# Shared feed-forward of a vision tower layer: where the result meets the residual

## The chip, the cores and the metric

One core of a Trainium2 chip. The metric is the device time of one launch in microseconds (us), the median of several runs. The engines are TensorE (PE in the rows; PEld is its loading of weights), VectorE (DVE), ScalarE (ACT), GpSimd (POOL) and SyncE (SP), which issues most transfers.

## The reference, cut to what matters

Three stages over 4096 tokens (16 sequences of 256) of width 512: a state-space kernel that makes `h`, attention, and a feed-forward with 32 routed experts and a shared part:

```python
h = ssm(x, ...)                              # (16, 256, 512)
h = h + attention(layernorm(h), ...)
x = layernorm(h)
topk_idx, topk_w = router(x, router_w, e_bias)   # 4 of 32 experts, group-limited
# tokens go to slots, 160 for each expert
out = scatter_add(experts(x[slots]) * slots_w)
shared = silu(x @ shared_gate.T) * (x @ shared_up.T) @ shared_down.T
return h + out + shared
```

## The kernel before, in words

Four programs run one after the other on each engine's queue: `state_space`, `attention`, `feed_forward` and `experts`. The change lies in `feed_forward`, which takes the tokens in `NBLK` = 8 blocks `n` of 512 (four tiles `q` of 128). For each block it computes the shared part, and the router, whose result is a slot number for each token and choice. Each product is made of three matmuls of high and low halves (`wh`, `wl`, `xh`, `xl`, `hh`, `hl`).

Every engine's instructions are in a fixed order written out by hand, with semaphores between engines. For one block:

- TensorE: eight groups of 12 matmuls for gate and up (`pg`, `pu`, L1026); transposes of the next block's normalised rows (`turn_x`, banks `tp`, L1037); the output groups `py` for q = 0 to 3, 12 matmuls each (L1127), the second half of the transposes after q = 0, the next block's `logits` (L1026, output `tp`) ahead of q = 3; then `count(n)` (L1094 to L1098, it waits for `chosen_ready` and for the bank that `keep_logits` frees) and `scores(n + 1)` (L1053). Then the next block's gate begins.
- ScalarE: silu (`sg`, L1174) and rounding (`hh`, L1177); then for each q the copy of `py` into the buffer `ys` (L1186), which has two halves and waits for `ys_free`. `raise_x` (L1137, `xh`) stands ahead of the copies of q = 0 and 1, and `keep_logits` (L1142, `lgT`) behind the copy of q = 2. `squash` (L1149, `score`) comes last.
- VectorE: `hidden` (`hf`, L1328), `lower_h` (`hl`, L1332), the whole of the router (`pick_groups`, `pick_expert`, `weigh`, `give_slots`), the statistics and the normalising of the next block, and `lower_x` (`xl`, L1219), which frees the `tp` banks for `logits`. `weigh` writes `chosenb` (L1293) and gives `chosen_ready`.
- GpSimd: `deviate(n + 1)` (L983), then `scatter(n - 1)`, 16 indirect transfers of rows to `slot_rows` (L994), and behind it in the same queue the four additions of block n, `hres <- ys + hres` (L1020). Block 7 has none: there VectorE adds at its queue's end (L1378).
- SyncE: loads the residual rows `hres` (one buffer for all blocks, L956), loads `xn` for block n + 2 when `scatter(n - 1)` has landed, and stores `hres` to `out` (L962) when all four additions are done. After block 1's store it also issues the twelve loads of the first experts' weights (L1420 to L1427), and then the `hres` load of block 2.

The expert stage begins when block 7's scatter has landed (`xg`, L1412; first transposes `px`, L1488).

Of the kernel before, what the change touches and what calls it, by code (L numbers as in the profile page):

```python
# [6 lines left out]
F32 = mybir.dt.float32  # L7
# [4 lines left out]
ALU = mybir.AluOpType  # L12
ACT = mybir.ActivationFunctionType
AX = mybir.AxisListType

P = 128
# [9 lines left out]
NG = D // P  # L26
# [12 lines left out]
TQ = 4  # L39
# [851 lines left out]
def feed_forward(nc, sem, tensors, banks, links, h2_dram, rw_in, bias_in, ident, tri_in, ones_in, iota_in, shared_w,  # L891
                 slot_rows, out, moe):

    (w, wh, wl, xn, hres, xh, xl, sg, hf, ys, rw, rwh, rwl, bias, tri, ones, iota, stat, mv, vare, half, rstd, lgT, score, sc,
     ga, gs, gpick, gmask, gcand, best, cand, oh, picked, chosenb, place, carry, wsel, wsum, slotf, slots, tok, hh, hl, bare) = tensors
    tp, pg, pu, py = banks
    s_full, exp_done, pta_free, pj_free, h2_stored = links
# [5 lines left out]
    tp_full, tp_free, xh_ready = two("tp_full"), two("tp_free"), sem("xh_ready")  # L903
    lgT_ready, score_ready, chosen_ready = sem("lgT_ready"), sem("score_ready"), sem("chosen_ready")
    gu_full, sg_ready, h_ready, hf_ready, hh_ready = two("gu_full"), two("sg_ready"), sem("h_ready"), two("hf_ready"), sem("hh_ready")
    py_full, py_free, ys_free = two("py_full"), two("py_free"), two("ys_free")
    slots_ready, slots_out, out_stored = sem("slots_ready"), two("slots_out"), sem("out_stored")
    bare_set, rows_cleared = sem("bare_set"), sem("rows_cleared")
    CLEARED = NE * CAP // P // 8
# [39 lines left out]
    def sp_program(sp):  # L949
        rows = out.rearrange("(t p) d -> p t d", p=P)  # L950

        for n in range(1, RX):
            load_x(sp, n)
        for n in range(NBLK):
            sp.wait_ge(out_stored, n * 16)
            sp.dma_start(hres[:], block_of(hrows, n)).then_inc(hres_in, 16)  # L956
            if n and n + 2 < NBLK:
                sp.wait_ge(slots_out[(n - 1) % 2], ((n - 1) // 2 + 1) * PER_BLOCK_OUT)
                load_x(sp, n + 2)
            for u in range(2):  # L960
                sp.wait_ge(ys_free[u], n * 2 + 2)
            sp.dma_start(block_of(rows, n), hres[:]).then_inc(out_stored, 16)  # L962
            if n == 1:
                moe.sp_head(sp)

    def pool_program(pool):
        g = nc.gpsimd

        def round_weights(k):
            pool.wait_ge(w_in[k], 16)  # L970
            g.tensor_copy(wh[:, k].rearrange("p c d -> p (c d)"), w[:, k]).then_inc(wh_done, 1)

        round_weights(0)
        round_weights(1)
        pool.wait_ge(s_full, ROOM)
        g.memset(half[:], -0.5).then_inc(pool_set, 1)
        g.iota(tok[:], [[P, NT]], base=0, channel_multiplier=1).then_inc(pool_set, 1)
        pool.wait_ge(pool_set, 2)
        moe.pool_consts(pool)

        def deviate(n):
            pool.wait_ge(mv_ready, n + 1)
            g.tensor_tensor(rstd[:], vare[:], half[:], ALU.pow).then_inc(rstd_ready, 1)  # L983

        def scatter(n):

            if n == 0:
                pool.wait_ge(rows_cleared, 8 * 16)
            pool.wait_ge(tok_set, n + 1 + min(n + 1, RX))
            pool.wait_ge(wt_ready, n + 1)  # L990
            pool.wait_ge(slots_ready, n + 1)
            for q in range(TQ):
                for k in range(TOPK):
                    g.indirect_dma_start(  # L994
                        slot_rows[:, :], bass.IndirectOffsetOnAxis(slots[:, n % 2, q, k:k + 1].bitcast(U32), 0),
                        xn[n % RX][:, q].rearrange("p c d -> p (c d)"), None, bounds_check=NE * CAP - 1, oob_is_err=False).then_inc(slots_out[n % 2], 16)

        def name_tokens(n):
            if n >= RX:
                pool.wait_ge(x_in[n % RX], (n // RX + 1) * TQ * 16)  # L1000
            g.tensor_copy(xn[n % RX][:, :, 0, MTOK], tok[:, n * TQ:n * TQ + TQ]).then_inc(tok_set, 1)
            if n < RX:
                g.memset(xn[n][:, :, :, MWT + TOPK:QW], 0.0).then_inc(tok_set, 1)

        deviate(0)
        round_weights(2)
        for n in range(NBLK):
            if n + 1 < NBLK:
                deviate(n + 1)
            name_tokens(n)  # L1010
            if n:
                scatter(n - 1)
            if n == NBLK - 1:
                scatter(n)
                break
            pool.wait_ge(hres_in, n * 16 + 16)
            for q in range(TQ):
                u = q % 2
                pool.wait_ge(py_free[u], n * 2 + (q // 2 + 1))
                g.tensor_tensor(hres[:, q], ys[:, u], hres[:, q], ALU.add).then_inc(ys_free[u], 1)  # L1020

    def exact(dst, terms):

# [109 lines left out]
    def raise_x(act, n, cs):  # L1133
        for c in cs:
            b, before = tp_use(f"x{c}", n)
            act.wait_ge(tp_full[b], before + 1)
            nc.scalar.activation(xh[:, c, :], tp[b][:], ACT.Copy).then_inc(xh_ready, 1)  # L1137

    def keep_logits(act, n):
        b, before = tp_use("lg", n)  # L1140
        act.wait_ge(tp_full[b], before + 1)
        nc.scalar.activation(lgT[:], tp[b][0:NE, :], ACT.Copy).then_inc(lgT_ready, 1)  # L1142
        act.wait_ge(lgT_ready, n + 1)
        act.sem_inc(tp_free[b], 1)
# [20 lines left out]
    def act_program(act):  # L1165
        A = nc.scalar.activation
        act_after(act)
        for n in range(NBLK):
            more = n + 1 < NBLK
            for f in range(NG):  # L1170
                u = f % 2
                act.wait_ge(hf_ready[u], n * 2 + f // 2)
                act.wait_ge(gu_full[u], n * 2 + (f // 2 + 1))
                A(sg[:, u], pg[u][:], ACT.Silu).then_inc(sg_ready[u], 1)  # L1174

                act.wait_ge(hf_ready[u], n * 2 + (f // 2 + 1))
                A(hh[:, f], hf[:, u], ACT.Copy).then_inc(hh_ready, 1)  # L1177
                if n == 0 and f == 0:
                    squash(act, 0)
            for q in range(TQ):  # L1180
                u = q % 2
                if q < 2 and more:
                    raise_x(act, n + 1, (2 * q, 2 * q + 1))
                act.wait_ge(ys_free[u], n * 2 + q // 2)
                act.wait_ge(py_full[u], n * 2 + (q // 2 + 1))
                A(ys[:, u], py[u][:], ACT.Copy).then_inc(py_free[u], 1)  # L1186
                if q == 2 and more:
                    keep_logits(act, n + 1)
            if more:
                squash(act, n + 1)  # L1190

# [83 lines left out]
    def dve_program(dve):  # L1275
# [30 lines left out]
        def give_slots(n):  # L1306
# [14 lines left out]
                dve.wait_ge(slots_out[n % 2], n // 2 * PER_BLOCK_OUT)  # L1321
            v.tensor_copy(slots[:, n % 2], slotf[:]).then_inc(slots_ready, 1)

        def hidden(n, f):
            u = f % 2
            dve.wait_ge(sg_ready[u], n * 2 + (f // 2 + 1))

            v.tensor_tensor(hf[:, u], pu[u][:], sg[:, u], ALU.mult).then_inc(hf_ready[u], 1)  # L1328
# [5 lines left out]
        for n in range(NBLK):  # L1334
# [31 lines left out]
            if more:  # L1366
                lower_x(dve, n + 1, (0, 1))
                pick_expert(n, 1)
                pick_expert(n, 2)
                lower_x(dve, n + 1, (2, 3))  # L1370
                pick_expert(n, 3)
                weigh(n)
                give_slots(n)
        dve.wait_ge(hres_in, NBLK * 16)
        for q in range(TQ):
            u = q % 2
            dve.wait_ge(py_free[u], (NBLK - 1) * 2 + (q // 2 + 1))
            v.tensor_tensor(hres[:, q], ys[:, u], hres[:, q], ALU.add).then_inc(ys_free[u], 1)  # L1378

    stage = Stage()  # L1380
    stage.sp_weights, stage.lower_w, stage.pool_bare, stage.sp_clear = sp_weights, lower_w, pool_bare, sp_clear
# [225 lines left out]
def build(nc, c_in, params, wqkvo, rope_tab, ident_in, identb_in, mask_in, rw_in, bias_in,  # L1607
# [5 lines left out]
    with ExitStack() as ctx:  # L1613
# [43 lines left out]
             ("oh", [P, TOPK, TQ, NE], F32), ("picked", [P, TQ, TOPK, NE], F32), ("chosenb", [P, TQ, NE], BF16),  # L1657
             ("place", [P, TQ, NE], F32), ("carry", [P, NE], F32), ("wsel", [P, TQ, TOPK], F32), ("wsum", [P, TQ], F32),
             ("slotf", [P, TQ, TOPK], F32), ("slots", [P, 2, TQ, TOPK], I32), ("tok", [P, NT], I32), ("step", [P, 2], F32), ("quarter", [P, 2], F32),
             ("sg", [P, 2, TB], F32), ("hf", [P, 2, TB], F32), ("ys", [P, 2, D], F32), ("xn21", [P, TQ, QP, QW], F32),  # L1660
             ("hres2", [P, TQ, D], F32), ("xn22", [P, TQ, QP, QW], F32), ("hh", [P, NG, TB], F32R), ("hl", [P, NG, TB], F32R),
             ("wg", [P, R, NG, DI], F32), ("wu", [P, R, NG, DI], F32), ("wd", [P, R, NI, D], F32),
             ("weight", [P, NE, 2], F32), ("dest", [P, NE, 2], I32), ("share_", [P, 2, 2, TOPK], F32), ("tokf", [P, 2, 2], F32)])
        (xn20, xh2, xl2, rw, rwh, rwl, bias, tri, ones2, iota, stat2, mv2, vare2, half2, rstd2, lgT, score, sc, ga, gs, gpick,
         gmask, gcand, best, cand, oh_, picked, chosenb, place, carry, wsel, wsum, slotf, slots, tok, step, quarter, sg, hf, ys, xn21, hres2,
         xn22, hh, hl, wg, wu, wd, weight, dest, share_, tokf) = later

        def banks(*plan):
            with ExitStack() as own:
# [13 lines left out]
        links = (sem("s_full"), sem("exp_done"), sem("pta_free"), [sem(f"pj_free{i}") for i in range(2)], sem("h2_stored"))  # L1683
        moe = experts(nc, sem, (wg, wu, wd, *wd_split, weight, dest, share_, tokf, step, quarter, *late),
                      (ebanks[0:2], [eg0, eg1], [eu0, eu1], ebanks[6:]), gate_in, up_in, down_in, ident, slot_rows, out)
        ffn = feed_forward(nc, sem, (stage_s[0], ws[1], ws[0], (xn20, xn21, xn22), hres2, xh2, xl2, sg, hf, ys, rw, rwh, rwl, bias,
                                     tri, ones2, iota, stat2, mv2, vare2, half2, rstd2, lgT, score, sc, ga, gs, gpick, gmask,
                                     gcand, best, cand, oh_, picked, chosenb, place, carry, wsel, wsum, slotf, slots, tok,
                                     hh, hl, attn_tensors[-1]),
# [101 lines left out]
```

## Time and profile before

| what | value |
|---|---|
| median of 3 runs | 1483.64 us (1477.4 to 1488.49) |
| profiled execution, its own time | 1472.49 us |
| its span, first to last instruction | 1470.7 us |
| mean granted TensorE clock | 0.964 |
| busy: TensorE, VectorE, ScalarE, GpSimd | 1267.2, 1049.0, 683.7, 464.0 us |

The span lies 1.8 us under the profiled execution's own time. All rows below are of this one execution, and their times count from its first instruction. The feed-forward stage takes about 855 to 1195 us of it.

### The profile page before, as it was taken

To read this page: it belongs to the slowest core of one execution; us is meant where nothing else is said; L and a number is where in the kernel's file an instruction comes from. 1 tells how busy PE (TensorE), PEld (TensorE's weight loads), DVE (VectorE), ACT (ScalarE), POOL (GpSimd) and SP (SyncE) were. 2 spreads that over 40 slices of the span, in tenths; PEclk is the share of its full clock that TensorE was granted. 3 is DMA by queue.
4 is the path that set the end of the run, shared out by engine and by line. 5 is a ranking of instruction groups with operands and counts; after the bars stand their busy time and mean duration, and the time that the engine had idled before them with its cause. 6 is when DMAs were issued, how large, how long until landed. Compare 5 with 4: busy or idle time off the path is not lost.

```text
span 1470.7 us, 25043 instructions
## 1 busy us (share of the span) xinstructions
PE 1267.2 (86%) x8800; PEld 1030.3 (70%) x8800; DVE 1049.0 (71%) x2812; ACT 683.7 (46%) x2024; POOL 464.0 (32%) x479
## 2 busy tenths in 40 slices
PE   0776499999999999999999589999999849999891
PEld 0665377777777777777777467777777648899780
DVE  8885578887778788787877658998989714444440
ACT  1994256656565665565655433333333213333230
POOL 2994211010111111011112102556666533434344
PEclk9999799999999999999999799999999979999995
DMA  4354444444555543334445231662221138898853
GB/s 154 73 116 94 115 144 123 138 136 140 170 170 166 160 115 105 99 96 119 130 115 157 92 100 61 250 223 83 80 79 44 60 109 259 292 291 282 286 141 40
DMA packets 125341, 206.16 MB, mean 140 GB/s; under 512 B 27761, under 2 KB 67057, under 8 KB 124320
## 3 DMA queue, kind: packets, MB, share of 16 engines
q1 hardware_dynamic: 96176, 167.65, 37.0%
q0 software_dynamic: 27760, 35.85, 9.4%
q8 instruction: 71, 1.16, 0.3%
q10 hardware_dynamic: 1280, 1.05, 0.3%
q14 instruction: 54, 0.44, 0.1%
HBM read 106.00 MB, written 85.20 MB: 130 GB/s over the span
## 4 chain that ended last, share of the span: by engine, by line
PE 52%; DVE 13%; ACT 11%; issue 10%; POOL 7%; DMA 6%; SPq 2%; ACTq 0%; POOLq 0%; DVEq 0%
PE pj L748 15%; PE pj L759 6%; POOL slot_rows L994 5%; PE peg L1500 4%; DMA out_h<-yr,dest 4%; PE peu L1500 4%; PE pta L816 3%; PE pg L1026 3%; PE pu L1026 3%; ACT turned L152 3%; ACT scaled L151 2%; DVE p L653 2%; PE pey L1512 2%; DVE tl L593 2%; PE s L800 2%
## 5 line engine op out<-in xcount | busy, mean ns | idle before, releaser
L481 POOL DMA_DIRECT2D stack<-tl x128 | 63.6, 503 | 358.8 <-DVE tl L593 355.9
L748 PE MATMUL pj<-wh_qkv,xh 128*128 128x512 f32 x384 | 160.4, 418 | 17.2 <-DVE tl L593 9.2
L748 PE MATMUL pj<-wh_qkv,xl 128*128 128x512 f32 x384 | 151.5, 395 | 0.0
L748 PE MATMUL pj<-wl_qkv,xh 128*128 128x512 f32 x384 | 151.0, 393 | 0.0
L994 POOL DMA_INDIRECT slot_rows<-xn,slots x128 | 128.9, 1007 | 49.4 <-issue 38.7
L653 DVE TENSOR_SCALAR p<-p,rden 128x128 f32<-128x128 f32 (+1 forms) x512 | 136.6, 320 | 6.8
L515 ACT ACTIVATE p<-s,nbias 128x128 f32<-128x128 f32 x256 | 90.4, 369 | 98.3 <-DVE nbias L643 98.3
L332 PE MATMUL psk<-q,cw 64*64 64x128 f32 x1024 | 65.8, 279 | 61.2 <-DVE q L285 61.2
L1578 DVE COPY xTe<-px 128x512 f32<-128x512 f32 x32 | 22.1, 692 | 127.0 <-PE px L1489 127.0
L332 PEld LDWEIGHTS psk<-q,cw 64*64 64x64 f32 x1024 | 59.0, 136 | 67.7 <-POOLq L317 45.8
L748 PEld LDWEIGHTS pj<-wh_qkv,xh 128*128 128x128 f32 x384 | 72.8, 190 | 40.6 <-DVE tl L593 15.6
L1466 POOL DMA_INDIRECT out_h<-ym,dest x32 | 50.7, 1584 | 158.2 <-DMA out_h<-yr,dest 125.0
L816 PE MATMUL pta<-ident,p 128*128 128x128 f32 x512 | 79.8, 279 | 17.2 <-DVE p L653 17.2
L748 PEld LDWEIGHTS pj<-wh_qkv,xl 128*128 128x128 f32 x384 | 72.6, 189 | 16.9
L816 PEld LDWEIGHTS pta<-ident,p 128*128 128x128 f32 x512 | 61.6, 143 | 30.4 <-DVE p L653 24.4
L1500 PE MATMUL peg<-xTe,wg 128*128 128x160 f32 x512 | 80.1, 310 | 2.1 <-DVE xTe L1579 2.1
L543 ACT ACTIVATE pt<-ptb 128x512 f32<-128x512 f32 x64 | 38.1, 596 | 94.0 <-PE ptb L816 94.0
L748 PEld LDWEIGHTS pj<-wl_qkv,xh 128*128 128x128 f32 x384 | 73.1, 190 | 12.5
L545 ACT ACTIVATE pt<-pta 128x512 f32<-128x512 f32 x128 | 76.8, 600 | 8.7 <-PE pta L816 7.8
L1500 PEld LDWEIGHTS peg<-xTe,wg 128*128 128x128 f32 x512 | 72.3, 194 | 8.9 <-issue 6.1
L1500 PE MATMUL peu<-xTe,wu 128*128 128x160 f32 x512 | 74.8, 299 | 0.0
L1500 PEld LDWEIGHTS peu<-xTe,wu 128*128 128x128 f32 x512 | 71.3, 190 | 0.0
(232 smaller groups left out, 3594.9 us busy)
## 6 DMA issues: line engine op xcount, KB each, us to landing
stack<-th SPq DMA_DIRECT2D x252, 128.0 KB, 3.8
stack<-tl POOLq DMA_DIRECT2D x128, 128.0 KB, 3.7
wg<-in_gate SPq DMA_DIRECT2D x32, 512.0 KB, 4.2
wu<-in_up SPq DMA_DIRECT2D x32, 512.0 KB, 5.1
wd<-in_down SPq DMA_DIRECT2D x32, 512.0 KB, 6.3
slot_rows<-bare SPq DMA_DIRECT2D x8, 1440.0 KB, 7.1
xg<-slot_rows SPq DMA_DIRECT2D x32, 288.0 KB, 2.8
hres<-h_dram SPq DMA_DIRECT2D x16, 512.0 KB, 4.8
```

The lines of the kernel that those rows point to most:

```text
L332: last = nc.tensor.matmul(psk[n % 2][rows, m, :], w[rows, i % 3, r, j].rearrange("p a c -> p (a c)"), q[rows, i % 3, r, j], start=(r == 0) ...
L481: g.dma_start(stack[t.other][part * DH:(part + 1) * DH, k, h].bitcast(F32), tl[h * DH:(h + 1) * DH, k].bitcast(F32)).then_inc(low_stacked, 16)
L515: last = A(dst, src, ACT.Exp, bias=nbias[:, u, h:h + 1], accum_out=den[:, u, h:h + 1])
L545: A(dst, pta[:], ACT.Copy).then_inc(pta_free, 1)
L653: last = v.tensor_scalar(p[:, h], p[:, h], rden[:, u, h:h + 1], None, ALU.mult)
L748: last = mm(dst, a, b, start=(m == 0), stop=(m == len(parts) - 1))
L759: last = mm(pj[u][:], x_, y, start=(m == 0), stop=(m == len(parts) - 1))
L816: last = nc.tensor.transpose(dst[:, h, :], src[:, h, :], ident[:])
L994: g.indirect_dma_start(slot_rows[:, :], bass.IndirectOffsetOnAxis(slots[:, n % 2, q, k:k + 1].bitcast(U32), 0), xn[n % RX][:, q].rearrange ...
L1026: last = nc.tensor.matmul(dst, a, b, start=(m == 0), stop=(m == len(parts) - 1))
L1466: g.indirect_dma_start(out[:, :], bass.IndirectOffsetOnAxis(dest[:, e, 0:1].bitcast(U32), 0), ym[:, k, :], None, bounds_check=T - 1, oob_i ...
L1500: last = mm(dst[:, k, :], w[:, e % R, c, k * P:(k + 1) * P], xT[:, u, c, :], start=(c == 0), stop=(c == NG - 1))
```

## The change

For all blocks, `hres[q] <- py[q] + hres[q]` is done by VectorE in one instruction that reads the PSUM bank `py` itself and then gives `py_free`. ScalarE's copy into `ys`, the buffer `ys`, the semaphores `ys_free` and GpSimd's four additions for each block are gone. SyncE's store waits for `py_free`. VectorE's four additions stand in its queue at set places: behind `pick_expert(n, 1)`, behind `lower_x` of (2, 3), behind `pick_expert(n, 3)` and behind `weigh`. In block 7 they stand at the end, as before. ScalarE's queue then holds `raise_x` of all four, `keep_logits` and `squash` in a row.

```diff
@@ sp_program
             for u in range(2):
-                sp.wait_ge(ys_free[u], n * 2 + 2)
+                sp.wait_ge(py_free[u], n * 2 + 2)
             sp.dma_start(block_of(rows, n), hres[:]).then_inc(out_stored, 16)
@@ pool_program
             if n == NBLK - 1:
                 scatter(n)
-                break
-            pool.wait_ge(hres_in, n * 16 + 16)
-            for q in range(TQ):
-                u = q % 2
-                pool.wait_ge(py_free[u], n * 2 + (q // 2 + 1))
-                g.tensor_tensor(hres[:, q], ys[:, u], hres[:, q], ALU.add).then_inc(ys_free[u], 1)
@@ act_program
-            for q in range(TQ):
-                u = q % 2
-                if q < 2 and more:
-                    raise_x(act, n + 1, (2 * q, 2 * q + 1))
-                act.wait_ge(ys_free[u], n * 2 + q // 2)
-                act.wait_ge(py_full[u], n * 2 + (q // 2 + 1))
-                A(ys[:, u], py[u][:], ACT.Copy).then_inc(py_free[u], 1)
-                if q == 2 and more:
-                    keep_logits(act, n + 1)
+            if more:
+                raise_x(act, n + 1, range(NG))
+                keep_logits(act, n + 1)
             if more:
                 squash(act, n + 1)
@@ dve_program
+        def add_out(n, q):
+            u = q % 2
+            dve.wait_ge(hres_in, n * 16 + 16)
+            dve.wait_ge(py_full[u], n * 2 + (q // 2 + 1))
+            v.tensor_tensor(hres[:, q], py[u][:], hres[:, q], ALU.add).then_inc(py_free[u], 1)
...
             if more:
                 lower_x(dve, n + 1, (0, 1))
                 pick_expert(n, 1)
+                add_out(n, 0)
                 pick_expert(n, 2)
                 lower_x(dve, n + 1, (2, 3))
+                add_out(n, 1)
                 pick_expert(n, 3)
+                add_out(n, 2)
                 weigh(n)
+                add_out(n, 3)
                 give_slots(n)
-        dve.wait_ge(hres_in, NBLK * 16)
-        for q in range(TQ):
-            u = q % 2
-            dve.wait_ge(py_free[u], (NBLK - 1) * 2 + (q // 2 + 1))
-            v.tensor_tensor(hres[:, q], ys[:, u], hres[:, q], ALU.add).then_inc(ys_free[u], 1)
+            else:
+                for q in range(TQ):
+                    add_out(n, q)
```

## Rows read from the trace of the kernel before

**Rows 1.** Busy time by engine in one block (start:end, length, busy, clock, DMA share, GB/s)
```profile
977.49:1016.75 39.26, 38.40 (x185) 30.23 (x184) 35.32 (x101) 12.57 (x20) 22.55 (x23) 1.00 0.28 91
```
**Rows 2.** Chain of work, end of block 2 (start, length, what)
```profile
976.50 0.97 POOL slot_rows L994
977.49 1.33 POOL hres L1020
...
979.43 0.48 ACT lgT L1142
```
**Rows 3.** Order of time, TensorE, ends of blocks 0, 2, 3 (start, length, instruction, idle before)
```profile
901.15 0.40 PE L1127 MATMUL py<-wh_shared,hl 128*128 128x512 f32 x1
902.11 0.50 PE L1026 MATMUL pg<-xh,wh_shared 128*128 128x512 f32 x1
...
978.84 0.39 PE L1127 MATMUL py<-wh_shared,hl 128*128 128x512 f32 x1
980.09 0.25 PE L1094 MATMUL tp<-chosenb,ones 128*128 128x32 bf16 x4 [0.86 <-ACTq L1144]
980.79 0.50 PE L1026 MATMUL pg<-xh,wh_shared 128*128 128x512 f32 x1
...
1018.37 0.39 PE L1127 MATMUL py<-wh_shared,hl 128*128 128x512 f32 x1
1019.58 0.50 PE L1026 MATMUL pg<-xh,wh_shared 128*128 128x512 f32 x1
```
**Rows 4.** Order of time, GpSimd and VectorE, ends of blocks 2 and 3
```profile
977.49 5.00 POOL L1020 TENSOR_TENSOR hres<-ys,hres 128x512 f32<-128x512 f32 x4
```
```profile
977.01 5.52 DVE L1300 TENSOR_SCALAR xn<-wsel 128x16 f32<-128x16 f32 x1
...
1021.80 0.18 DVE L1300 TENSOR_SCALAR xn<-wsel 128x16 f32<-128x16 f32 x1
```
**Rows 5.** Tiles and lines by themselves (ns min/median/max, first and last start)
```profile
L1378 DVE TENSOR_TENSOR hres<-ys,hres x4: 692/693/753, 1173.0 to 1181.0; 128x512 f32<-128x512 f32 x4
```
```profile
L1219 DVE TENSOR_TENSOR xl<-tp,xh x32: 675/680/691, 846.8 to 1129.2; 128x512 fp32r<-128x512 f32 x32
```
**Rows 6.** Order of time, VectorE, end of block 0
```profile
889.77 0.94 DVE L1232 TENSOR_TENSOR oh<-iota,xn 128x128 f32<-128x128 f32 x1
...
892.90 1.38 DVE L1284 SCALAR_TENSOR_TENSOR sc<-oh,sc 128x128 f32<-128x128 f32 x1
...
894.41 1.28 DVE L1219 TENSOR_TENSOR xl<-tp,xh 128x512 fp32r<-128x512 f32 x2
```
**Rows 7.** Order of time, TensorE in the output groups of blocks 0 and 3
```profile
894.48 0.40 PE L1127 MATMUL py<-wh_shared,hl 128*128 128x512 f32 x1
895.83 0.39 PE L1026 MATMUL tp<-xh,rwh 128*32 128x512 f32 x1 [0.95 <-DVE xl L1219]
...
1010.25 0.40 PE L1127 MATMUL py<-wh_shared,hh 128*128 128x512 f32 x1
...
1013.04 0.40 PE L1026 MATMUL tp<-xh,rwh 128*32 128x512 f32 x1
```
**Rows 8.** Order of time, VectorE, in the second half of block 3
```profile
1008.64 0.28 DVE L1194 TENSOR_TENSOR picked<-oh,score 128x128 f32<-128x128 f32 x1
...
1010.99 1.28 DVE L1219 TENSOR_TENSOR xl<-tp,xh 128x512 fp32r<-128x512 f32 x2
...
1015.51 0.28 DVE L1293 TENSOR_TENSOR chosenb<-cand 128x128 bf16<-128x128 f32 x1
```
**Rows 9.** SyncE's issue of block 2's residual load, then DMA share in a stretch (columns as in 1)
```profile
952.22 0.43 SPq L956 DMA_DIRECT2D hres<-h_dram  x1
```
```profile
968.00:973.00 5.00, 5.00 (x23) 4.03 (x22) 4.69 (x15) 1.46 (x3) 3.78 (x5) 1.00 0.13 44
```
**Rows 10.** Chain of work, block 7
```profile
1149.08 0.61 ACT sg L1174
...
1197.75 1.09 PE px L1488 x4
```

More of the change, by code:

```diff
@@ L892, in feed_forward @@
                  slot_rows, out, moe):
-    (w, wh, wl, xn, hres, xh, xl, sg, hf, ys, rw, rwh, rwl, bias, tri, ones, iota, stat, mv, vare, half, rstd, lgT, score, sc,
+    (w, wh, wl, xn, hres, xh, xl, sg, hf, rw, rwh, rwl, bias, tri, ones, iota, stat, mv, vare, half, rstd, lgT, score, sc,
      ga, gs, gpick, gmask, gcand, best, cand, oh, picked, chosenb, place, carry, wsel, wsum, slotf, slots, tok, hh, hl, bare) = tensors
@@ L905, in feed_forward @@
     gu_full, sg_ready, h_ready, hf_ready, hh_ready = two("gu_full"), two("sg_ready"), sem("h_ready"), two("hf_ready"), sem("hh_ready")
-    py_full, py_free, ys_free = two("py_full"), two("py_free"), two("ys_free")
+    py_full, py_free = two("py_full"), two("py_free")
     slots_ready, slots_out, out_stored = sem("slots_ready"), two("slots_out"), sem("out_stored")
@@ L1659, in build @@
              ("slotf", [P, TQ, TOPK], F32), ("slots", [P, 2, TQ, TOPK], I32), ("tok", [P, NT], I32), ("step", [P, 2], F32), ("quarter", [P, 2], F32),
-             ("sg", [P, 2, TB], F32), ("hf", [P, 2, TB], F32), ("ys", [P, 2, D], F32), ("xn21", [P, TQ, QP, QW], F32),
+             ("sg", [P, 2, TB], F32), ("hf", [P, 2, TB], F32), ("xn21", [P, TQ, QP, QW], F32),
              ("hres2", [P, TQ, D], F32), ("xn22", [P, TQ, QP, QW], F32), ("hh", [P, NG, TB], F32R), ("hl", [P, NG, TB], F32R),
@@ L1664, in build @@
         (xn20, xh2, xl2, rw, rwh, rwl, bias, tri, ones2, iota, stat2, mv2, vare2, half2, rstd2, lgT, score, sc, ga, gs, gpick,
-         gmask, gcand, best, cand, oh_, picked, chosenb, place, carry, wsel, wsum, slotf, slots, tok, step, quarter, sg, hf, ys, xn21, hres2,
+         gmask, gcand, best, cand, oh_, picked, chosenb, place, carry, wsel, wsum, slotf, slots, tok, step, quarter, sg, hf, xn21, hres2,
          xn22, hh, hl, wg, wu, wd, weight, dest, share_, tokf) = later
@@ L1685, in build @@
                       (ebanks[0:2], [eg0, eg1], [eu0, eu1], ebanks[6:]), gate_in, up_in, down_in, ident, slot_rows, out)
-        ffn = feed_forward(nc, sem, (stage_s[0], ws[1], ws[0], (xn20, xn21, xn22), hres2, xh2, xl2, sg, hf, ys, rw, rwh, rwl, bias,
+        ffn = feed_forward(nc, sem, (stage_s[0], ws[1], ws[0], (xn20, xn21, xn22), hres2, xh2, xl2, sg, hf, rw, rwh, rwl, bias,
                                      tri, ones2, iota, stat2, mv2, vare2, half2, rstd2, lgT, score, sc, ga, gs, gpick, gmask,
```

## The prediction

> **What bounds the kernel now.** The stage of the change is read first by its busy times. In one block TensorE works for 38.40 us of 39.26, VectorE 35.32, GpSimd 22.55, ScalarE 12.57 [rows 1]: TensorE is the bound of the stage, and a block can shrink by hardly more than what TensorE waits. The second view is the chain of work. At the end of block 2 it runs from GpSimd's last indirect transfer to its first addition of block 2, then ScalarE's copies, then ScalarE's `lgT` [rows 2]. The additions stand behind 16 transfers in GpSimd's queue; the copy of q = 2 waits for the addition that frees `ys`; `keep_logits` stands behind that copy, and `count` waits for the bank that it frees. The third view, TensorE in order of time, tells what this costs: the reader should compare how long TensorE takes from the start of its last `py` matmul to the start of the next gate group. At the end of block 0, where GpSimd had no transfers ahead of its additions, it is 902.11 - 901.15 = 0.96 us; at the end of block 2 it is 980.79 - 978.84 = 1.95, with 0.86 us idle put down to ScalarE's release; at the end of block 3 it is 1019.58 - 1018.37 = 1.21 [rows 3]. There are three handovers of the long kind (blocks 2, 4, 6) and three of the middle kind (1, 3, 5); each kind repeats to 0.01 us. The fourth view is what GpSimd's additions do to VectorE: four in a row hold GpSimd for 5.00 us, and in that time a VectorE instruction on 16 elements takes 5.52 us where the same one takes 0.18 a block later [rows 4]. So VectorE loses 5.3 us of each block from 1 to 6, but at a place where nothing on TensorE waits for it: `chosenb` is out by then, and TensorE has 22 us of gate and up ahead.
>
> **The change part by part.**
>
> GpSimd's additions and ScalarE's copies go. Their busy time is worth nothing by itself. What is on the path is the chain of [rows 2]: with it gone, `keep_logits` follows `logits` directly, some 2.5 us before `count` needs the bank. What is late next at that place is `chosenb`, costed below. If the handover falls to the 0.96 us of block 0 [rows 3], the long ones give 0.99 each and the middle ones 0.25: 3 x 0.99 + 3 x 0.25 = 3.7 us.
>
> Block 0 is a case of its own. There the additions come one by one while VectorE picks experts, and stretch two of its instructions to 0.94 and 1.38 us [rows 6] where instructions of that shape take 0.28 to 0.29 [rows 8]: 0.65 + 1.09 = 1.74 us. So `lower_x` ends at 894.41 + 1.28 = 895.69 [rows 6], the logits begin 0.14 later, at 895.83, where by the pace of 0.23 us for a matmul they could have begun at 894.71 [rows 7]. Without the stretch and with one addition of 0.69 put ahead, `lower_x` ends at 894.64 and the logits begin at 894.78: a gain of 1.05 us.
>
> VectorE gets four additions for a block. The trace doesn't show this one with its operand in PSUM and its output over an operand; the nearest rows are the addition from SBUF, 0.69, and the subtraction of the same size that reads a bank of PSUM, 0.68 [rows 5], of which the second in a row costs 0.60 (1.28 for two) [rows 8]. I take 0.65 and keep 0.60 and 0.69 as near ends; as the far end stands GpSimd's 5.00 / 4 = 1.25 us for the same addition [rows 4]. By load it is 4 x 0.65 = 2.6 us on VectorE against 5.3 given back, so in blocks 1 to 6 it comes out 2.7 us less busy. What matters is where each one stands, since the router is a chain in one queue. In block 3 [rows 7, 8]:
> - q = 0 begins at about 1008.9, behind `pick_expert(3, 1)`, two microseconds after its group is complete, and ends at 1009.6. TensorE's q = 2 group, which now waits for that, began at 1010.25; 0.14 of release leaves a slack of 0.5 us. Nothing is lost.
> - `lower_x` of (2, 3) then ends at 1010.99 + 1.28 + 0.65 = 1012.92 instead of 1012.27. The logits began at 1013.04. With the 0.14 us from `lower_x` to the matmul they can begin at 1013.06. The slack is used up; the loss is 0 to 0.1 us in each of six blocks (its ends are additions of 0.60 and 0.69), and I take 0.05 each, 0.3 in all.
> - q = 1 and q = 2 follow, so `chosenb`, which ended at 1015.51 + 0.28 = 1015.79, ends 3 x 0.65 = 1.95 later, at 1017.74. `count` could begin one matmul after 1018.37 [rows 3], at 1018.60. With the release there are some 0.7 us to spare. Nothing is lost.
> - q = 3 stands in front of `give_slots`, which waits for `count` anyway, and its own group is complete just before that.
>
> The Trainium skill, page "VectorE: DVE Perf Modes", section on the TRN2 errata, speaks against reading PSUM here: it gives VectorE 58 cycles and one an element from SBUF but 120 and one an element from PSUM, at 0.96 GHz, so 65 ns more for each addition. The sum by it would lose about 0.06 us more a block at the logits, 0.4 us in all. The two rows above go the other way, 680 ns with a PSUM operand and 692 without [rows 5].
>
> VectorE also takes a wait for the residual rows, in front of the first addition, and behind it stand the rest of the router and `lower_x`, for which TensorE waits. In most blocks the load lands some 30 us early. Block 2 is the exception: its load is issued at 952.22 behind the twelve weight loads, and the DMA engines are saturated until about 967; from 968 to 973 their share is 0.13 [rows 9]. VectorE would come to this wait at about 968. The load itself is issued a little earlier too, since the store ahead of it waits for VectorE's last addition and no longer for GpSimd. I cost it at 0, with 1.5 us once as the other bound.
>
> SyncE's stores come about 1 to 2 us earlier. They queue ahead of `hres` and weight loads that nobody waits for in blocks other than 2. GpSimd's `deviate` and scatter wait for VectorE's statistics, not for the additions, so they stay where they are against TensorE. Block 7: its path is silu of f = 1 at 1149.08, the router on VectorE, the last scatter, and the first expert transposes at 1197.75 [rows 10]. Nothing of the change lies on it; the additions are last in VectorE's queue, as before. It moves as a whole with TensorE's start of the block. The expert stage is untouched.
>
> The sum, against the profiled execution: 3.7 + 1.05 - 0.3 = 4.4 us, so 1472.5 - 4.4 = 1468.1. The profiled execution lies under all three runs; in the same ratio (0.997) the median of 1483.64 becomes 1479.2. I say 1479. With the bounds of the steps (the logits 0 to 0.6, `hres` 0 to 1.5, and what may remain of the 0.25 us in the middle handovers) the gain is 2 to 5 us.
>
> **The rivals.**
> 1. More comes off, since VectorE is 2.7 us ahead in every block and small stalls of TensorE elsewhere close as well. For it: a block spends 39.26 - 38.40 = 0.86 us idle on average over TensorE's busy time [rows 1], and the handover is not all of it in the middle blocks. Against it: the matmuls follow one another at their pace, and VectorE waits for ScalarE's silu at each later step. At most the block falls to 38.1, another 3 us over seven blocks: 8 us, 1476.
> 2. It changes nothing (the change doesn't do what it is for): TensorE's handover is late for another reason than the chain shows, or `chosenb` takes the place of `lgT` to the same moment. For it: the slack of `chosenb` is below a microsecond. Then the time is 1484, less block 0's 1 us.
> 3. Slower: VectorE's queue becomes what TensorE waits for. The mechanism is the additions ahead of `lower_x` and of `chosenb`, and it decides from the point where an addition with its waits takes over 0.65 us at the logits, and over 0.9 at `count` (three of them in 2.7 us). At 1.25 us, the far end, the logits lose 1.25 - 0.63 = 0.6 a block, and `count` comes 3 x 1.25 - 2.67 - 0.6 = 0.5 later still: 1.1 us in each of six blocks and about as much in block 0, 7.7 us against the gain of 4.7, so 3 us slower, 1487. With a wait for `hres` of 1.5 on top, 1488. For it: the slack at the logits is nil by my own count. Against it: both near rows for the cost are under 0.70.
>
> **How the numbers follow.** The forecast (1477 to 1482) has 0.65, rival 1 0.12, rival 2 0.13, rival 3 0.10. All four are within 1% of 1484, which is about what a measurement of this kernel can tell from no change: the three runs of before spread over 0.75%. So the sign of the median is nearly as much a matter of spread as of mechanism. The range takes in rival 3 above and rival 1 below, and that spread: 1470 to 1488. Beyond 1% on either side needs a shift of 15 us, 2 us in each block; TensorE hasn't so much to give, and VectorE would have to double its additions twice. I leave 0.05 for faster and 0.05 for slower.
>
> **What would show it.** Right: all seven handovers of TensorE at about 1.0 us, no idle put down to ScalarE's release at L1094; no VectorE instruction of 5 us; the first logits within 0.1 us of TensorE's pace; blocks of 38.6 to 38.8 us against a mean of 39.26; block 7 and the experts unchanged in length. Wrong: idle time of TensorE ahead of the logits or of `count`, put down to `xl` or `chosenb`; a wait of VectorE for `hres` in block 2; an addition from PSUM of over 0.7 us; or a change of length behind 1195 us, where the change has no work.

## The result and the profile after

The changed kernel takes 1474.68 us (median of 20 runs, 1469.07 to 1486.3) against 1483.74 for the kernel before, measured beside it: ratio 0.995, 95% interval 0.9926 to 0.9975. The forecast was 1479, within 1% and 4.4 us shorter. Measured twice more, the median was 1478.74 and 1478.78 us and the ratio 1.0001 (0.9978 to 1.0024) and 0.9983 (0.9957 to 1.0008). The mean of the three ratios is 0.998, some 3 us.

The profiled execution of the changed kernel is one of its longer ones, so its whole span must not be read against that of before. What can be compared is the stage, from the first logits matmul of block 0 to the first expert transposes (`px`). The gate of a block is its first `pg` matmul; a handover is the time from the start of the last `py` matmul to the start of the next gate. The parts of the stage, in us:

| trace | whole | block 0, to the gate of block 1 | six blocks, gate to gate | block 7, gate to `px` |
|---|---|---|---|---|
| before | 341.20 | 45.56 | 235.70 | 59.94 |
| changed | 335.44 | 44.44 | 231.93 | 59.07 |

First the chain of work of the kernel before, then the changed kernel's span and chain, from their pages.

```profile
PE 52%; DVE 13%; ACT 11%; issue 10%; POOL 7%; DMA 6%; SPq 2%; ACTq 0%; POOLq 0%; DVEq 0%
```

```profile
span 1482.3 us, 24956 instructions
...
PE 60%; DVE 14%; ACT 10%; DMA 7%; issue 5%; POOL 1%; SPq 1%; ACTq 0%; POOLq 0%; DVEq 0%
```

GpSimd's share of the chain is down from 7% to 1%. Next one block of the changed kernel by engine (columns as in [rows 1]).

```profile
982.16:1020.69 38.53, 38.53 (x187) 30.44 (x185) 32.42 (x108) 10.42 (x16) 17.14 (x18) 1.00 0.29 93
```

TensorE is busy for all of 38.53 us. VectorE went from 35.32 to 32.42, as its 5.3 us of being held went and four additions came. Next TensorE in order of time in the changed kernel, at the end of block 3 (TensorE's line numbers are 6 lower than before, those of VectorE's router and `lower_x` 12), and VectorE around the places that the prediction costed.

```profile
1014.18 0.39 PE L1121 MATMUL py<-wh_shared,hl 128*128 128x512 f32 x1
1014.41 0.40 PE L1020 MATMUL tp<-xh,rwh 128*32 128x512 f32 x1
...
1019.74 0.40 PE L1121 MATMUL py<-wh_shared,hl 128*128 128x512 f32 x1
1019.98 0.27 PE L1088 MATMUL tp<-chosenb,ones 128*128 128x32 bf16 x4
```

```profile
1007.00 1.27 DVE L1207 TENSOR_TENSOR xl<-tp,xh 128x512 fp32r<-128x512 f32 x2
...
1010.01 0.28 DVE L1182 TENSOR_TENSOR picked<-oh,score 128x128 f32<-128x128 f32 x1
1010.22 0.68 DVE L1316 TENSOR_TENSOR hres<-py,hres 128x512 f32<-128x512 f32 x1
1010.82 0.28 DVE L1216 TENSOR_REDUCE xn<-sc 128x4 f32<-128x128 f32 x1
...
1012.84 1.28 DVE L1207 TENSOR_TENSOR xl<-tp,xh 128x512 fp32r<-128x512 f32 x2
1014.04 0.68 DVE L1316 TENSOR_TENSOR hres<-py,hres 128x512 f32<-128x512 f32 x1
...
1016.67 0.68 DVE L1316 TENSOR_TENSOR hres<-py,hres 128x512 f32<-128x512 f32 x1
...
1018.39 0.28 DVE L1281 TENSOR_TENSOR chosenb<-cand 128x128 bf16<-128x128 f32 x1
...
1019.41 0.18 DVE L1288 TENSOR_SCALAR xn<-wsel 128x16 f32<-128x16 f32 x1
...
1020.24 0.69 DVE L1316 TENSOR_TENSOR hres<-py,hres 128x512 f32<-128x512 f32 x1 [0.40 <-PE py L1121]
```

`count` begins 0.24 us after the last `py` matmul, with no wait for ScalarE; in [rows 3] it began 1.25 after it in block 2. The instruction on 16 elements that took 5.52 us in [rows 4] takes 0.18. All seven handovers are 0.94 to 0.96 us. The logits follow the matmul before them at TensorE's pace of 0.23 us, in block 0 too, where 0.95 us of idle stood ahead of them [rows 7]. The addition's own row:

```profile
L1316 DVE TENSOR_TENSOR hres<-py,hres x32: 680/683/692, 894.3 to 1179.4; 128x512 f32<-128x512 f32 x32
```

One wait is new, and only in block 4: TensorE's first output group waits for the last `hl`.

```profile
1046.17 0.50 PE L1121 MATMUL py<-wh_shared,hh 128*128 128x512 f32 x1 [0.44 <-DVE hl L1326]
```

That block takes 39.04 us where blocks 3, 5 and 6 take 38.51 to 38.53. ScalarE's silu of the third part starts 17.00 us after the block's gate there and 16.70 to 16.72 after it in the others. The same lateness stands in block 4 of all seven traces whose ScalarE queue has lost the copies, and in none of the other six. Why it comes isn't shown.

### The profile page after: what moved, and what is told of

Same layout as the page of the kernel before. It is cut to its first block, busy times and chain, and to the rows that moved or that the text cites. A ratio compares the mean times of both kernels' runs of the same rounds, so it can differ in the third digit from the quotient of the medians.

```text
span 1482.3 us, 24956 instructions
## 1 busy us (share of the span) xinstructions
PE 1273.1 (86%) x8753; PEld 1036.2 (70%) x8800; DVE 1029.4 (69%) x2840; ACT 666.2 (45%) x1992; POOL 430.5 (29%) x451
## 3 DMA queue, kind: packets, MB, share of 16 engines
q10 hardware_dynamic: 1280, 1.05, 0.3%
## 4 chain that ended last, share of the span: by engine, by line
PE 60%; DVE 14%; ACT 10%; DMA 7%; issue 5%; POOL 1%; SPq 1%; ACTq 0%; POOLq 0%; DVEq 0%
PE pj L748 15%; PE pj L759 6%; DMA out_h<-yr,dest 5%; PE py L1121 5%; PE pg L1020 5%; PE pu L1020 4%; PE peg L1496 4%; PE peu L1496 3%; PE pta L816 3%; DVE p L653 3%; ACT turned L152 2%; ACT scaled L151 2%; PE s L800 2%; DVE tl L593 2%; PE pey L1508 2%
## 5 line engine op out<-in xcount | busy, mean ns | idle before, releaser
L543 ACT ACTIVATE pt<-ptb 128x512 f32<-128x512 f32 x64 | 38.1, 596 | 95.8 <-PE ptb L816 95.8
```

## The experiments

Every kernel here computes the whole reference; those that add work say so. The stage and its parts are in one table at the end of this section.

**changed_again**: the changed kernel, unaltered.

> The changed kernel once more, beside the kernel before. The stage is measured in the trace from the first logits matmul of block 0 to the first expert transposes: 341.2 us before, 335.4 in the first profile of the changed kernel. Theory (a chain of copy, addition and logits broken, nothing else): 335.2 to 335.7 again, all seven handovers at 0.93 to 0.97 us, and the attention and expert stages differ from run to run by more than the change moves, with no side of their own. Rival (the expert stage has slowed or sped up with the change): its length, 273 us before and 286.5 in the first profile of the changed kernel, stays over 280 here. Ratio of times 0.993 to 0.998.

Stage 335.32 us. Ratio 1.0001 (0.9978 to 1.0024), above the expected 0.993 to 0.998. The expert stage took 279.1. The stage repeats to 0.1 us; the end-to-end gain wasn't seen this time.

**logits_first**: the kernel before with two lines of ScalarE's order exchanged.

```diff
@@ act_program
             for q in range(TQ):
                 u = q % 2
...
+                if q == 2 and more:
+                    keep_logits(act, n + 1)
                 act.wait_ge(ys_free[u], n * 2 + q // 2)
                 act.wait_ge(py_full[u], n * 2 + (q // 2 + 1))
                 A(ys[:, u], py[u][:], ACT.Copy).then_inc(py_free[u], 1)
-                if q == 2 and more:
-                    keep_logits(act, n + 1)
```

> The kernel before with one step moved: ScalarE keeps the logits ahead of its copy of q = 2, not behind it. Copies and GpSimd's additions all stay, and so does their hold on VectorE. Theory: the handover was late by the order on ScalarE alone, so all handovers fall to 0.95 us and the stage loses 3.7 us (337.5); block 0's stretched instructions (1.1 us) and block 7's length (59.9) stay. Ratio 0.9975. Rival (VectorE's hold of 5 us is what costs): handovers stay at 1.95 and 1.21, stage 341.

Stage 336.88 us, ratio 0.9986 (0.9957 to 1.0015). In this kernel's order of time GpSimd still adds behind its transfers and ScalarE still waits for it, but behind the logits; TensorE goes on at once (ScalarE, GpSimd, VectorE, TensorE).

```profile
1016.35 0.59 ACT L1142 ACTIVATE lgT<-tp 32x512 f32<-32x512 f32 x1 [4.90 <-PE tp L1026]
1019.24 0.60 ACT L1188 ACTIVATE ys<-py 128x512 f32<-128x512 f32 x1 [2.31 <-POOL hres L1020]
```

```profile
1017.90 5.03 POOL L1020 TENSOR_TENSOR hres<-ys,hres 128x512 f32<-128x512 f32 x4
```

```profile
1017.28 5.74 DVE L1302 COPY xn<-xn 128x108 f32<-128x108 f32 x1
```

```profile
1018.72 0.39 PE L1127 MATMUL py<-wh_shared,hl 128*128 128x512 f32 x1
1018.95 0.27 PE L1094 MATMUL tp<-chosenb,ones 128*128 128x32 bf16 x4
...
1019.66 0.50 PE L1026 MATMUL pg<-xh,wh_shared 128*128 128x512 f32 x1
```

All handovers are 0.94 or 0.95, while VectorE is held as long as ever (5.74 us on one copy). So the order on ScalarE was what made TensorE late at the handovers, and VectorE's hold costs nothing in these six blocks: from the second on they take 38.51 to 38.55 us. The stage loses 4.0 us, a little more than the 3.7 expected. Block 0 keeps its 45.57 us: there the stretch of VectorE's router is on the path.

**vector_adds_from_copy**: half of the change.

```diff
@@ pool_program
...
-            for q in range(TQ):
-                u = q % 2
-                pool.wait_ge(py_free[u], n * 2 + (q // 2 + 1))
-                g.tensor_tensor(hres[:, q], ys[:, u], hres[:, q], ALU.add).then_inc(ys_free[u], 1)
@@ dve_program, called at the places of the changed kernel
+        def add_out(n, q):
+            u = q % 2
+            dve.wait_ge(hres_in, n * 16 + 16)
+            dve.wait_ge(py_free[u], n * 2 + (q // 2 + 1))
+            v.tensor_tensor(hres[:, q], ys[:, u], hres[:, q], ALU.add).then_inc(ys_free[u], 1)
```

> Half of the change: VectorE adds, at the places of the changed kernel, but from ScalarE's copy, which stays with its order and its wait. Theory: GpSimd's place in the chain was the cost, so handovers reach 0.95 to 1.0, and block 0 gains its 1.1 us; the additions in block 7 still read two operands in SBUF, so the last scatter stays stretched and block 7 is 59.9 us, not 59.1. Stage 336.3 to 336.6. Rival (ScalarE's copy costs as well): a handover above 1.2 in every block, stage 338 or more.

Stage 336.71 us, ratio 0.999 (0.9966 to 1.0014). Handovers 0.94 to 0.95, and block 0 gains its 1.1. With the copies and their order in place, it is enough that VectorE adds. Block 7 takes 59.47, not the expected 59.9. Block 2 is 39.98 us long instead of 38.6, by a wait that the prediction had only as a bound (VectorE, then TensorE, block 2):

```profile
971.07 0.69 DVE L1322 TENSOR_TENSOR hres<-ys,hres 128x512 f32<-128x512 f32 x1 [1.40 <-DMA hres<-h_dram]
```

```profile
975.14 0.39 PE L1020 MATMUL tp<-xh,rwh 128*32 128x512 f32 x1 [1.18 <-DVE xl L1213]
```

VectorE waits 1.40 us for the residual rows, behind the weight loads, and TensorE waits 1.18 for `lower_x` behind it. The load was issued at 953.04, 11.6 us after the block's gate, and took 18.0 us to land. In the trace of the changed kernel it was issued at 954.21, 10.7 us after the gate, and took 17.5, so it landed at about 971.7; the addition began at 971.77 and waited for nothing. The margin was 0.1 us there and in the second trace, and 0.4 in the third.

**additions_doubled**: four more additions in each of blocks 0 to 6 of the changed kernel.

```diff
@@ add_out
+            if n + 1 < NBLK:
+                v.tensor_tensor(ys[:, u], py[u][:], hres[:, q], ALU.add)
             v.tensor_tensor(hres[:, q], py[u][:], hres[:, q], ALU.add).then_inc(py_free[u], 1)
```

> The changed kernel with a second addition of the same form into a spare buffer ahead of each in blocks 0 to 6, so four more of 0.6 us a block on VectorE. Theory by slacks read from the changed kernel's trace (0.15 us at the logits, 1.2 at count): logits late by 0.45, count by a further 0.2, so 0.65 us in each of seven blocks, 4.5 us on the stage, 340. By the slacks of the prediction (none at the logits, 0.7 at count): 0.6 and 0.5, 7.5 us, 343. Rival (VectorE has room, additions cost nothing wherever they stand): 335.5.

Stage 339.27 us: 3.8 longer than the changed kernel's, 0.55 us in each block. Ratio 1.0006 (0.9986 to 1.0027) to the kernel before. In each block TensorE waits at the logits (this is block 2):

```profile
978.22 0.39 PE L1121 MATMUL py<-wh_shared,hl 128*128 128x512 f32 x1
978.87 0.40 PE L1020 MATMUL tp<-xh,rwh 128*32 128x512 f32 x1 [0.26 <-DVE xl L1207]
```

The logits begin 0.65 us after the matmul before them instead of 0.23, so 0.42 late (0.45 was expected from the slack of 0.15), and the handover is 1.04 instead of 0.95. That is the place that the prediction's third rival named, with more slack than it had reckoned.

**before_again**: the kernel before against itself.

> The kernel before against itself, for what the measurement tells from nothing, and for a second trace of it. Ratio 0.998 to 1.002 with the interval holding 1. Stage (first logits matmul of block 0 to first expert transposes) 341.0 to 341.5 us as in the first trace, with handovers of 0.96, 1.20 and 1.95 in turn; the stages around it differ by several us. Rival (the stage itself varies by as much as the change gives): 336 to 346.

Ratio 0.9987 (0.9947 to 1.0027). Stage 340.46 us, below the expected 341.0: blocks 0 to 6 together are as in the first trace to 0.05 us (one by one to 0.12), block 7 is 59.25 instead of 59.94.

**first_add_late**: one addition moved by 4 us in VectorE's queue.

```diff
@@ dve_program
                 pick_expert(n, 1)
-                add_out(n, 0)
                 pick_expert(n, 2)
                 lower_x(dve, n + 1, (2, 3))
+                add_out(n, 0)
                 add_out(n, 1)
```

> The changed kernel with VectorE's addition of q = 0 moved behind lower_x of (2, 3), where q = 1 follows it. TensorE's group of q = 2 waits for it. Theory (one queue in order, the place is the price): the addition ends 4.0 us later than in the changed kernel, the group begins 2.8 us late in each of seven blocks, 19.5 us on the stage, 355; ratio 1.010, slower than the kernel before. Rival (the wait is made up behind it, since the logits and count had room): under 8 us, 343.

1501.4 us, ratio 1.0154 (1.0109 to 1.02): slower than the kernel before. Stage 357.91, 22.5 more than the changed kernel's, where 19.5 were expected. A block takes 41.4 us instead of 38.6, as expected, but two of the seven, blocks 0 and 3, take 1.5 more. TensorE in block 3 shows it, with the busy times of blocks 3 and 4 below (columns as in [rows 1]):

```profile
1027.31 0.50 PE L1121 MATMUL py<-wh_shared,hh 128*128 128x512 f32 x1 [2.52 <-DVE hres L1316]
...
1028.95 0.63 PE L1121 MATMUL py<-wh_shared,hh 128*128 128x512 f32 x1
1029.37 0.63 PE L1121 MATMUL py<-wl_shared,hh 128*128 128x512 f32 x1
```

```profile
995.15:1038.02 42.87, 40.35 (x187) 31.35 (x185) 32.61 (x108) 10.42 (x16) 17.18 (x18) 0.96 0.29 91
1038.02:1079.82 41.80, 38.83 (x186) 30.36 (x184) 32.83 (x108) 10.42 (x16) 17.50 (x18) 1.00 0.24 78
```

Soon behind the idle 2.5 us, matmuls follow at 0.42 us instead of 0.23: the granted clock is 0.50 from 1028.8 to 1032.0. Over that block it is 0.96, over the next 1.00. Block 0 has such a stretch too (0.97 over the block).

**last_router_first**: VectorE's queue of block 7 in the changed kernel.

```diff
+        def last_block(n):
+            score_groups(dve, n)
+            pick_groups(dve, [0, 1, 2])
+            hidden(n, 0)
+            keep_groups()
+            pick_expert(n, 0)
+            lower_h(n, 0)
+            hidden(n, 1)
+            pick_expert(n, 1)
+            lower_h(n, 1)
+            pick_expert(n, 2)
+            pick_expert(n, 3)
+            weigh(n)
+            hidden(n, 2)
...
```

> The changed kernel with VectorE's queue of block 7 put in another order: all three picks of groups ahead of the first hidden part, the picks of experts between the hidden parts. In the changed kernel VectorE waits 1.85 and 1.36 us for silu inside the router's chain of block 7. Theory (the chain to the last scatter is the router's, and its start is now free of GpSimd's hold): those 3.2 us come off the stage, 332.2, block 7 at 55.9. Rival (TensorE's or ScalarE's next step is late instead): block 7 at 58 or more.

1468.68 us, ratio 0.9938 (0.9907 to 0.997). Stage 331.99, block 7 at 55.65: 3.4 us less. The last `count`'s wait for `chosenb` fell from 5.77 us to 2.33 (the changed kernel, then this one):

```profile
1161.85 0.29 PE L1088 MATMUL tp<-chosenb,ones 128*128 128x32 bf16 x4 [5.77 <-DVE chosenb L1281]
```

```profile
1156.25 0.29 PE L1088 MATMUL tp<-chosenb,ones 128*128 128x32 bf16 x4 [2.33 <-DVE chosenb L1281]
```

**last_block_from_psum**: the kernel before, with the additions of block 7 alone as in the changed kernel. ScalarE's four copies of that block are gone as well, and the last store waits for `py_free`.

```diff
@@ dve_program, block 7
-            dve.wait_ge(py_free[u], (NBLK - 1) * 2 + (q // 2 + 1))
-            v.tensor_tensor(hres[:, q], ys[:, u], hres[:, q], ALU.add).then_inc(ys_free[u], 1)
+            dve.wait_ge(py_full[u], (NBLK - 1) * 2 + (q // 2 + 1))
+            v.tensor_tensor(hres[:, q], py[u][:], hres[:, q], ALU.add).then_inc(py_free[u], 1)
```

> The kernel before with only block 7 changed: its four additions read PSUM, its copies are gone. Theory (VectorE's additions with both operands in SBUF stretch GpSimd's transfers of the last scatter, three of them by 0.87 us together): block 7 falls from 59.94 to 59.1, all else as before, stage 340.4. Rival (block 7's gain in the changed kernel came from its earlier start against the scatter of block 6): 59.9.

Stage 340.55 us, block 7 at 59.27, from a single run. Against the first trace of before that is 0.67 less, against `before_again` nothing; how much the additions cost depends on where they fall, as the last section shows.

**changed_third** and **before_third**: both kernels once more.

> The changed kernel a third time: its ratio was 0.995 in the first measurement and 1.000 in the second, where the stage gives 0.996. Theory (the stage's 5.8 us is all, the rest is spread of the other stages): ratio 0.993 to 0.999, stage 335.3 again, expert stage anywhere between 270 and 285 us. Rival (the expert stage is longer with the change, which eats the gain): ratio at 1.000 again and an expert stage over 279.

> The kernel before, one more trace: stage 340.4 to 341.2 us; its expert stage, 273 and 276 so far, tells whether that stage is really shorter than in the changed kernel (286.5, 279.1). Theory: between 270 and 285 without a side. Rival: under 277 again.

Ratio 0.9983 (0.9957 to 1.0008) for the changed kernel; `before_third` is one more trace without a ratio. Stages 335.50 and 340.84 us. Expert stages 276.9 and 273.6: the rival of `changed_third` (over 279) didn't come, that of `before_third` (under 277 again) did.

**residual_ahead**: on top of last_router_first, the weight loads go behind the `hres` load of block 2.

```diff
@@ sp_program
             sp.dma_start(hres[:], block_of(hrows, n)).then_inc(hres_in, 16)
+            if n == 2:
+                moe.sp_head(sp)
...
-            if n == 1:
-                moe.sp_head(sp)
```

> The kernel with block 7's router first, and SyncE issues the load of block 2's residual rows ahead of the twelve weight loads, not behind them. Theory (in the changed kernel that load lands at the very moment VectorE needs it, 17 us after its issue, and costs nothing): it lands in 4 to 6 us, the stage stays at 332.0, no block changes by more than 0.1 us; ratio 0.992 to 0.995. Rival (the load already costs part of a microsecond in block 2): block 2 shorter by 0.3 or more, 331.6.

1467.43 us, ratio 0.9898 (0.9864 to 0.9932): it beats both kernels. Stage 332.12, so the step itself gave nothing in this trace, as expected: block 2 takes 38.68 us against 38.63. The slowest of the `hres` loads lands in 8.4 us now instead of 16.8; in the expectation it was 4 to 6. The ratio, some 15 us, is beyond the expected 0.992 to 0.995, and the stage gives 8.7 of it. No trace shows where the rest lies: the profiled execution, at 1479.16 us, is the longest of its eight.

| trace | stage | block 0 | six blocks | block 7 | expert stage |
|---|---|---|---|---|---|
| before | 341.20 | 45.56 | 235.70 | 59.94 | 273.0 |
| before_again | 340.46 | 45.55 | 235.66 | 59.25 | 276.0 |
| before_third | 340.84 | 45.56 | 235.78 | 59.50 | 273.6 |
| changed | 335.44 | 44.44 | 231.93 | 59.07 | 286.5 |
| changed_again | 335.32 | 44.44 | 231.84 | 59.04 | 279.1 |
| changed_third | 335.50 | 44.47 | 231.88 | 59.15 | 276.9 |
| logits_first | 336.88 | 45.57 | 231.35 | 59.96 | 277.4 |
| vector_adds_from_copy | 336.71 | 44.48 | 232.76 | 59.47 | 278.7 |
| additions_doubled | 339.27 | 45.01 | 235.18 | 59.08 | 284.4 |
| first_add_late | 357.91 | 48.77 | 250.19 | 58.95 | 277.9 |
| last_router_first | 331.99 | 44.44 | 231.90 | 55.65 | 268.9 |
| last_block_from_psum | 340.55 | 45.56 | 235.72 | 59.27 | 274.1 |
| residual_ahead | 332.12 | 44.49 | 231.85 | 55.78 | 286.8 |

## Why the prediction was right, and where it missed

The range, the side of 1% and the mechanism at the handovers held; several steps missed. By the stage the gain is 5.4 us (means of three traces each, 340.83 and 335.42) against the 4.4 forecast, above the prediction's own bounds of 2 to 5: 3.8 from the six blocks, 1.1 from block 0, 0.5 from block 7. The time itself could decide nothing. The first measurement, 1474.68, lies under the forecast's 1477 to 1482 and nearest to the first rival's 1476; the two later ones, 1478.74 and 1478.78, lie inside. Where a median falls here is as much a matter of spread as of the sum.

**The handovers.** Forecast: from 0.96, 1.2 and 1.95 to 0.96 everywhere, 3.7 us, less 0.3 at the logits. Measured: 0.95 everywhere and 3.83 over six blocks (means of three traces each, 235.71 and 231.88). In the first traces the six handovers fall from 9.46 us together to 5.69, by 3.77, which is all that the six blocks lose. `logits_first` shows the cause: the exchange of two steps on ScalarE gives 4.4 us over the same six blocks, more than the whole change, with copies, additions and GpSimd's hold in place. The difference is in two things that the prediction didn't have, and that nearly cancel in the changed kernel. In the traces of before, TensorE begins the output matmuls that need the last `hl` 0.2 us later in blocks 2, 4 and 6 (25.16 to 25.17 us after the gate) than in block 3 (24.96 in the first trace); in the changed kernel it is 25.09 in block 2 and 24.95 in block 6. Block 4, in turn, loses some 0.4 us by the new wait for `hl`. No experiment was made on either.

**The logits.** A step that failed: "The slack is used up; the loss is 0 to 0.1 us". There is no loss. The working put the addition's whole 0.65 us into VectorE's queue. Read from one `lower_x` to the next it was 1010.99 - 1005.62 = 5.37 us before and is 1012.84 - 1007.00 = 5.84 after, so the addition costs the queue 0.47 us though its row says 0.68. The rows show how: the addition starts at 1010.22, before `picked` has ended (1010.01 + 0.28), and the router's next step at 1010.82, before the addition has, while the router's steps that use each other's results start about 0.04 us after the one before has ended. The two more ahead of `chosenb` cost 1.03 together (1018.39 - 1012.84 against 1015.51 - 1010.99 = 4.52 [rows 8]): that of q = 1, right behind `lower_x`, costs 0.60, that of q = 2 the other 0.43. So TensorE has 0.15 us to spare at the logits. From the prediction's slacks, nil there and 0.7 at `count`, `additions_doubled` was to cost 7.5 us, from those of the changed kernel's trace 4.5, and 3.8 came.

**Block 0.** Forecast 1.05 us, measured 1.11. `logits_first` kept the stretch and lost this gain; `vector_adds_from_copy` lost the stretch and had it.

**Block 7.** Forecast: "Nothing of the change lies on it". It gained 0.5 us (59.56 to 59.09, means of three). The prediction looked for dependences and overlooked that VectorE's additions run beside GpSimd's last scatter, which is on the path. The scatter is 0.5 us shorter: 21.63 us from its first transfer to its last on average before, 21.12 after.

**The wait for `hres`.** Costed at 0 with 1.5 us as the other bound. It was 0 in the three traces of the changed kernel and 1.40 in `vector_adds_from_copy`. That bound was real, and the value taken was right by 0.1 to 0.4 us, which is luck. The prediction also has the load landing "some 30 us early" in most blocks; in block 3 of the changed kernel it is 14: issued at 990.44, landed 5.5 later, needed at 1010.22.

**The rivals.** The first (more comes off) is partly what happened: 5.4 us on the stage, with the blocks at 38.5 to 39.0, not 38.1. The second is out by the handovers. The third names the right place, as `additions_doubled` and `first_add_late` show: 4 us more of delay for one addition makes the kernel 1.5% slower than before.

**What stays open.** The stage gives 5.4 us, a ratio of 0.996; the three measurements give 0.998 on average, each to about 0.0025. The prediction named a change of length behind 1195 us as a sign against it, and that sign can't be dismissed: the expert stage is 274.2 us on average in the three traces of before and 280.8 in the three of the changed kernel. In the five traces in which GpSimd still adds in blocks 0 to 6 it takes 273.0 to 277.4 us, and six of the eight in which VectorE adds lie above that. But these eight go from 268.9 to 286.8, and the two ends belong to kernels that differ only in the place of SyncE's weight loads. The traces can't tell a cost of the change there from spread, and the times don't exclude one of 2 us.

## What to carry to other kernels

When an engine's queue mixes a step that others wait for with a step that waits for a slow engine, put the first ahead; here two exchanged steps gave most of what two removed ones did. Work moved into a queue costs by its place, not by its row of 0.68 us: 0.43 to 0.47 us between steps that depend on one another, 0.60 behind `lower_x`, and 2.8 us a block where it stood 4 us too late. A load that moves nearer to its use should be checked against what is queued ahead of it, in every block and not in the typical one.

## What the runs showed of the hardware

**VectorE's additions from SBUF lengthen GpSimd's indirect transfers.** In the kernel before, at the last scatter (GpSimd, then VectorE, in order of time):

```profile
1175.58 1.39 POOL L994 DMA_INDIRECT slot_rows<-xn,slots  x1 [0.30 <-issue]
1177.27 0.98 POOL L994 DMA_INDIRECT slot_rows<-xn,slots  x1 [0.30 <-issue]
1178.55 1.21 POOL L994 DMA_INDIRECT slot_rows<-xn,slots  x1 [0.30 <-issue]
```

```profile
1175.41 0.69 DVE L1378 TENSOR_TENSOR hres<-ys,hres 128x512 f32<-128x512 f32 x1 [1.69 <-ACT ys L1186]
1178.21 0.69 DVE L1378 TENSOR_TENSOR hres<-ys,hres 128x512 f32<-128x512 f32 x1 [2.11 <-ACT ys L1186]
```

A transfer's issue that begins inside such an addition takes 1.39 or 1.21 us instead of 0.98. From the first to the last of the 16 it takes 22.08, 21.38 and 21.44 us in the three traces of before, 22.08 in `logits_first`, and 21.12 in each trace of the changed kernel, whose additions read PSUM and SBUF. In `last_block_from_psum` all 16 take 0.98 and the whole 21.23; in `vector_adds_from_copy`, where VectorE adds from SBUF, one takes 1.22 and the whole 21.47. The Trainium skill, page "SBUF — State Buffer", section "SBUF: two separate sides", says that VectorE and GpSimd share a pair of SBUF ports which a VectorE instruction with two SBUF inputs takes against a GpSimd one that reads SBUF. The rows of the transfers agree. In the other direction GpSimd's additions hold VectorE for 5.52 us [rows 4], though the held instruction reads one tensor only.

**Reading PSUM cost VectorE nothing.** The addition takes 683 ns with `py` in PSUM and 684 with `ys` in SBUF (medians of 32, the second in `vector_adds_from_copy`); the four of [rows 5] took 693. The 65 ns more that the table of the Trainium skill, page "VectorE: DVE Perf Modes", section on the TRN2 errata, would give are not in these rows.

**An idle stretch of TensorE can cost more than its length.** Of seven waits of 2.5 us in `first_add_late`, two (blocks 0 and 3) were followed by a stretch at a granted clock of 0.50, the lower of its two levels, that cost 1.5 us more; the other five weren't, and why these two isn't shown. The waits of up to 1.6 us in the other kernels' blocks 0 to 6 weren't either.
